# 32 identity transposes on TensorE around the first adjacency transposes of a graph layer with routed experts

**Trace summary.** How to read it: one execution, slowest core, us unless ns; L and a number is a source line. 1 busy time by engine, 2 the same in 40 slices (tenths; PEclk the granted TensorE clock), 3 DMA queues, 4 the chain that set the end, 5 groups by cost and what they waited for, 6 DMA issues and landing times.

```text
span 524.4 us, 14419 instructions
## 1 busy us (share of the span) xinstructions
PE 481.2 (92%) x3329; PEld 391.7 (75%) x3330; DVE 431.2 (82%) x1984; ACT 333.7 (64%) x692; POOL 373.4 (71%) x408
## 2 busy tenths in 40 slices
PE   1799999999999999999989999999999999999970
PEld 1666776676776766666757999999999999999960
DVE  5799999999999999999777887777877777777650
ACT  1478877877877878778766555555555555555520
POOL 3335878888888888877877777777775665655761
PEclk9999999999999999999999999999999999999995
DMA  9923233233233233210144433333432222322110
GB/s 223 290 82 97 70 109 121 69 108 113 68 107 112 69 113 114 69 34 25 50 109 116 99 95 97 91 97 113 115 95 77 80 80 72 85 80 60 42 37 0
DMA packets 68985, 48.23 MB, mean 92 GB/s; under 512 B 9011, under 2 KB 64567, under 8 KB 68928
## 3 DMA queue, kind: packets, MB, share of 16 engines
q1 hardware_dynamic: 58976, 29.73, 22.4%
q0 software_dynamic: 8448, 17.52, 9.9%
q10 hardware_dynamic: 1504, 0.35, 0.3%
HBM read 29.42 MB, written 18.66 MB: 92 GB/s over the span
## 4 chain that ended last, share of the span: by engine, by line
PE 57%; DVE 17%; POOL 11%; issue 7%; ACT 4%; DMA 1%; ACTq 0%; DVEq 0%; SPq 0%; POOLq 0%
PE ps_h L621 6%; PE ps_h L623 6%; PE ps_h L622 6%; POOL pow_out L425 6%; PE ps_f L635 6%; PE ps_g L635 6%; PE ps_u L635 6%; PE ps_a L635 6%; POOL table L446 4%; DVE x2hat L966 4%; PE ps_x L610 3%; PE ps_g L557 2%; PE ps_u L526 2%; PE ps_f L517 2%; PE ps_h L545 2%
## 5 line engine op out<-in xcount | busy, mean ns | idle before, releaser
L446 POOL DMA_INDIRECT table<-rows,index x128 | 139.6, 1091 | 35.5 <-issue 34.1
L474 POOL DMA_INDIRECT out_dram<-result,token x136 | 135.2, 994 | 39.7 <-issue 32.9
L783 ACT ACTIVATE hidden_q<-ps_h,b_col 128x512 f32<-128x512 f32 x136 | 93.2, 686 | 87.8 <-PE ps_h L623 87.7
L745 ACT ACTIVATE hidden<-ps_h,b_col 128x512 f32<-128x512 f32 x128 | 85.2, 697 | 25.8 <-PE ps_h L547 25.6
L425 POOL TENSOR_TENSOR pow_out<-pow_in,minus_half 128x8 f32<-128x8 f32 x32 | 53.3, 1666 | 40.9 <-DVE pow_in L957 40.9
L621 PE MATMUL ps_h<-yhat_hi,w_hi 128*128 128x512 f32 x136 | 64.5, 474 | 0.4 <-ACT hidden_q L783 0.4
L545 PE MATMUL ps_h<-x2hat_hi,w_hi 128*128 128x512 f32 x128 | 59.1, 461 | 2.2 <-issue 1.4
L622 PE MATMUL ps_h<-yhat_lo,w_hi 128*128 128x512 f32 x136 | 53.5, 393 | 0.0
L623 PE MATMUL ps_h<-yhat_hi,w_lo 128*128 128x512 f32 x136 | 53.5, 393 | 0.0
L546 PE MATMUL ps_h<-x2hat_lo,w_hi 128*128 128x512 f32 x128 | 50.7, 396 | 0.0
L547 PE MATMUL ps_h<-x2hat_hi,w_lo 128*128 128x512 f32 x128 | 50.5, 394 | 0.0
(11 more groups left out here) (143 smaller groups left out, 1156.5 us busy)
## 6 DMA issues: line engine op xcount, KB each, us to landing
rows_b<-table SPq DMA_DIRECT2D x136, 69.5 KB
x_in<-in_x_dram SPq DMA_DIRECT2D x32, 256.0 KB, 3.1
adj_in<-in_adj_dram SPq DMA_DIRECT2D x32, 256.0 KB, 3.5
out_dram<-result,token POOLq DMA_INDIRECT x136, 2.3
wd_sb<-in_L_ffn_Wd_dram SPq DMA_DIRECT2D x4, 512.0 KB, 8.0
table<-rows,index POOLq DMA_INDIRECT x128, 2.6
table<-filler SPq DMA_DIRECT2D x9, 69.5 KB
bd_all<-in_L_ffn_bd_dram SPq DMA_DIRECT2D x1, 512.0 KB, 6.4
```

The lines of the kernel that those rows point to most:

```text
L446: pool.indirect_dma_start(table, bass.IndirectOffsetOnAxis(ap=index[:, n % UR, t:t + 1], axis=0), rows[:, n % UR, t], None).then_inc(scatt ...
L474: pool.indirect_dma_start(out_rows, bass.IndirectOffsetOnAxis(ap=token[:, q.slot, t:t + 1], axis=0), result[:, q.slot, t], None, bounds_ch ...
L745: act.activation(hidden[:, c], ps_h[c % 2][:], ACT.Gelu, bias=b1_col[:, c:c + 1]).then_inc(h_sb, 1)
L783: act.activation(hidden_q[:, q.slot2, c], ps_h[c % 2][:], ACT.Gelu, bias=b1_col[:, c:c + 1]).then_inc(bh_sb, 1)
```

**Old kernel.**

| | before |
|---|---|
| median of 3 runs | 526.14 us (526.09 to 527.42) |
| profiled execution, its own time | 526.23 us |
| its span | 524.4 us |
| TensorE busy (matmul) | 481.2 us, 92% |
| TensorE weight load busy | 391.7 us, 75% |
| VectorE busy | 431.2 us, 82% |
| ScalarE busy | 333.7 us, 64% |
| GpSimd busy | 373.4 us, 71% |
| chain that ended last | TensorE 57%, VectorE 17%, GpSimd 11%, issue 7% |
| TensorE busy in the first 13 us slice | 1 tenth, then 7, then 9 |

**Reference program.**

```python
def gnn(h, adj, W, b):
    degree = jnp.sum(adj, axis=-1)
    d = degree ** -0.5                       # 0 where infinite
    norm_adj = adj * d[:, :, None] * d[:, None, :]
    return relu(einsum('bnm,bmo->bno', norm_adj, einsum('bnf,of->bno', h, W) + b))

def ffn(x, W1, b1, Wg, bg, Wd, bd):
    H = gelu(x @ W1 + b1)                    # 128 -> 512
    probs = softmax(H @ Wg + bg)             # 8 experts
    assign = argmax(probs)
    return probs[assign] * (H @ Wd[assign] + bd[assign])   # for each token

x = x + gnn(layernorm(x), adj, gnn_W, gnn_b)
x = x + ffn(layernorm(x), W1, b1, Wg, bg, Wd, bd)
```

**Change tried.** Ahead of the pipeline TensorE now makes 8 transposes of the identity into the bank `ps_g`, then group 0's adj transposes (taken out of the body c = -1), then 24 more transposes of the identity. Nothing reads what they write, and `ps_g` is first used for results by `gate` of group 0, later in the same stream.

```diff
+            def warm(n):
+
+                for i in range(n):
+                    pe.transpose(ps_g[:, 0:P], ident[:], ident[:])
+
...
                 if two:
                     hidden_chunk(two, 1)
-                if nxt:
+                if nxt and not (isinstance(k, int) and c == A_FIRST):
                     adj_transposes(nxt)
                 if isinstance(k, int) and c == 0:
                     fold_transpose()
...
+            warm(8)
+            adj_transposes(group(0, 0))
+            warm(24)
             phase_a(pe, body)
```

**Forecast.** TensorE fills 92% of the span, but waits in the first 33 us run mostly over VectorE. 526.14 - 1.9 (capped gain) + 0.2 (clock risk) = 524.4 us, range 523.6 to 526.0; faster by over 0.3% had 0.48.

**Outcome.** The kernel needs nearly the same time, 0.23% less.

| | before | after |
|---|---|---|
| median | 526.68 us (22 runs) | 525.29 us (22 runs) |
| range | 525.95 to 528.26 us | 524.55 to 527.50 us |
| profiled execution, its own time | 526.23 us | 526.75 us |
| its span | 524.4 us | 524.9 us |
| TensorE busy | 481.2 us | 485.9 us |

The ratio is 0.9977, with a 95% interval of 0.9969 to 0.9986: faster by about 1.2 us, less than 0.3%. The before is now measured with 22 runs; its median lies 0.5 us above the three-run figure that the prediction started from.

A forecast was written before the change was run, and what follows sets the result against it.

The forecast's parts named there:

- TensorE starts at half speed and the transposes lift it: First mix and linear, 2.08 and 2.05 us at half speed, would each save 1.0 us at full speed after added transposes.
- The added work is free: Before the first mix at 11.66, idle TensorE runs all 36 transposes in at most 9.7 us, ending near 10 us.
- The gain is capped at 1.9 us by VectorE: VectorE's addition at 18.78 can move only to the end of splitting w1 at 16.89, whatever more TensorE saves.
- The give-back of the clock's fall: TensorE idles about 4 us before the first x2 transposes; half speed there would return 0.8 to 1.5 us; 0.2 taken off.
- The way to slower: Clock doesn't rise in the added stretch, mix pushed past 13 us, later rise missed: about 528 us; slower given 0.06.

**Why the time moved by 1.2 us, and where the prediction missed.**

**The main cause.** The kernel became 0.23% faster (ratio 0.9977, 0.9969 to 0.9986, about 1.2 us) because the added transposes keep TensorE busy up to the first mix, so that this mix and the linear behind it run at full speed and VectorE no longer waits 1.90 us for their result; that wins 2.0 us. Half of it is given back: TensorE then has nothing to do for 3.56 us ahead of the first x2 transposes, its granted clock falls to 0.50 in this gap, and the x2 transposes, a mix and the first hidden chunks run at half speed until about 30 us. With 24 more transposes in just this gap the kernel took 524.45 us, a ratio of 0.9961, and its profile showed 1.95 us won in place of 0.95. With the 24 transposes taken out and the 8 kept, the ratio was 1.0005 and the profile that of before.

**TensorE starts at half speed and the transposes lift it: right.** The prediction read this from durations, as the same eight pieces took 2.08 us at 11.66 and 1.06 us at 26.04, although the granted clock read 1.00. The trace of before has no clock record ahead of a rise at 23.9 us; with the change the first record is the rise at 12.9 us. The first mix went from 2.08 to 1.16 us and the first linear from 2.05 to 1.13. The Trainium skill, page "TensorE: Matmul & The Clock Gate", Part 1, says that "the default state is throttled, and activity releases the throttle"; the trace agrees, by the 2.08 and 1.16 us. The same page warns under "Seeing it yourself" that recorded clock events on trn2 aren't fully to be trusted. Here the 1.00 beside the mix of 2.08 us misled because no clock record stood behind it; the records that there are agree with the durations.

**The added work is free: right, with less to spare than was thought.** The prediction had the 36 transposes end near 10 us, with some at full speed, against a mix that could start at 11.66. They ended at 10.8 us, with 0.75 us to spare, in the profile of the kernel that also fills the later gap. In the changed kernel's own profile the 24 took 5.13 us, nearly all at half speed, and ended as the mix could start (group 0's load was 1.5 us later there, and the mix too). Without the first 8 they ended at about 11.6 us, and the mix started at 11.56. The mix was delayed in none of them: it started 5.95 us after group 0's degree sum, in before and in each of these kernels.

**The gain is capped at 1.9 us by VectorE: right.** The prediction had TensorE save about 2.6 us and the relus move by 2.5; by the profiles they moved by 2.20 us (their start 17.61 less 5.71, against 16.90 less 7.20). Either is more than the cap: VectorE's addition of the relus, which had waited 1.90 us, comes behind the splitting of w1 in VectorE's stream. Measured from the start of group 0's degree sum it moved from 13.07 to 11.08 us, 1.99 us, and stands directly behind the splitting. That is slightly more than the wait, as it starts 0.08 us before the splitting's recorded end (18.28 against 18.36). A wait is worth about its own length at most, whatever the work behind it saves.

**The give-back of the clock's fall: the mechanism was named, its size in the sum was wrong.** The prediction saw a gap of about 4 us coming (it was 3.56), priced a fall of the clock there at 0.8 to 1.5 us, and then took only 0.2 us off, as for an unlikely event. The fall came in the profile of the change and again in that of the kernel without the first 8, and cost 1.0 to 1.2 us: the lead over before shrank from 2.00 to 0.95 us with the change, and from 1.99 to 0.82 us without the first 8. This term is why the forecast gain of 1.7 us, and the leaning towards more than 0.3%, missed the measured 1.2 us; 1.9 less 1.0 would have given 0.9. The profile alone gives 0.95 us, the timed runs 0.7 to 1.6 us; the two agree within the interval. The forecast time itself, 524.4 us, lay 0.9 us below the measured 525.29; of this 0.54 us is the before, 526.68 us with 22 runs against 526.14 with three.

**Why the half-speed stretch cost there and not elsewhere.** TensorE's work between the x2 transposes and the next linear was, in before, only just hidden: behind it TensorE waited 0.61 us for VectorE, at 32.69. At half speed the x2 transposes took 1.11 us where they took 0.66, and VectorE waited 0.31 us for what follows from them, which cost 0.4 us. Then the next linear started 1.46 us later than with the gap filled (30.60 less 7.20, against 27.51 less 5.57), VectorE waited 0.32 us for the relus, another 0.4 us, and at TensorE's last group 1.05 us of the 2.00 were gone. In the kernel with the gap filled the clock happened to fall at 16.4 us too, and a mix at 2.05 us cost nothing there, since behind it lay the gap in which TensorE waits for VectorE (3.56 us in the changed kernel).

**The way to slower** (no rise of the clock in the added stretch, the mix pushed past 13 us, about 528 us) did not come: in all three profiled kernels with the 24 transposes the first mix took 1.16 us.

**What to carry to other kernels.**

A TensorE that starts slow can be readied with idle-time work, here for the price of nothing, but the gain is the length of the wait that ends, not the time that TensorE saves. Making its early groups faster lengthens the idle gaps behind them, and a gap that used to be harmless can now let the clock fall: look for the next gap of the new schedule and price it at full size in the sum, not as a risk. When a profile has an odd span, look first at when the first load landed, and compare from there.

**What the runs showed of the hardware.**

The granted clock that the views show means nothing ahead of the trace's first clock record. It read 1.00 over a mix of 2.08 us in the kernel before, whose first record is a rise at 23.9 us. From the first record on it agrees with the durations: 0.50 over a mix of 1.91 us, 1.00 over one of 1.06 us.

Transposes of the identity, whose results nobody reads, raise the clock: with the 24 taken out the first mix was back at 2.08 us. The rise came at 12.9 us in the changed kernel, 0.24 us before the first mix, and its 24 transposes took 5.13 us, nearly all at half speed. It came at 11.1 us without the first 8, 0.4 us before the mix. In the kernel with the later gap filled it came at 9.5 us and the 24 took 4.27 us; there the load came early, and the 36 transposes ran on without the 1.60 us of idle time behind the first 8. So the margin was thin in two of three profiles; whether 24 suffice in every execution is not shown.

In the changed kernel the clock fell at 23.15 us, some 1.7 us after TensorE's last piece at 21.48, and in the kernel with the gap filled at 16.37 us, about 1.1 us after the linear had ended at 15.24, though the changed kernel stayed at full speed at the same place of the schedule. What sets these moments stays open here.
